# Bringing a patch of values to 120 partitions in one transfer per block, instead of one patch row of eight blocks to twelve

### Which function is being tuned?

```python
v = (xh @ vp_w.T + vp_b).reshape(n, h, w, c)          # values: 8 images, 64 x 64 pixels, 256 channels
offset, mask = om[..., :2 * P], om[..., 2 * P:3 * P]  # for 8 groups of 32 channels, 9 points each
acc  = corner(y0, x0, wy0 * wx0) + corner(y0, x1, wy0 * wx1)
acc += corner(y1, x0, wy1 * wx0) + corner(y1, x1, wy1 * wx1)   # bilinear sampling of v
out = jnp.einsum('nglpc,nglp->nglc', acc, mask)
x = x + (out @ op_w.T + op_b)                         # transposed back to channels first
```

### Which lines change?

A load of `V` used to bring one row of the patches of eight neighbouring blocks: 12 partitions, ten apart, 8 KB each. Now it brings the whole patch of one block: 120 neighbouring partitions, 1 KB each. A block row takes eight transfers of 120 KB instead of ten of 96 KB. The order of the patch pixels on the partitions turns from column by column to row by row, and the selection matrix and its offsets follow.

```diff
-        V_IMG = [16 * RH * sum(len(strips[s]) for s in range(k, NS, 2)) for k in range(2)]
+        V_IMG = [16 * NBX * sum(len(strips[s]) for s in range(k, NS, 2)) for k in range(2)]
...
                 for i, by in enumerate(strips[s]):
-                    for r in range(RH):
-                        corner = v_pad[n, BH * by + r, 0, 0:1]
-                        src = bass.AP(corner.tensor, corner.offset, [[C, RW], [BW * C, NBX], [1, C]])
-                        sp.dma_start(V[r:r + RH * (RW - 1) + 1:RH, s % 2, NBX * i:NBX * (i + 1)], src) \
+                    for bx in range(NBX):
+                        corner = v_pad[n, BH * by, BW * bx, 0:1]
+                        src = bass.AP(corner.tensor, corner.offset, [[WP * C, RH], [C, RW], [1, C]])
+                        sp.dma_start(V[:, s % 2, NBX * i + bx], src) \
                             .then_inc(v_in[s % 2], 16)
...
-                    at = (BW - 1) * RH + BH - 1 - (px * RH + py)
+                    at = (BH - 1) * RW + BW - 1 - (py * RW + px)
...
-                    pe.wait_ge(v_in[s % 2], n * V_IMG[s % 2] + 16 * RH * sum(len(strips[k]) for k in range(s % 2, s + 1, 2)))
+                    pe.wait_ge(v_in[s % 2], n * V_IMG[s % 2] + 16 * NBX * sum(len(strips[k]) for k in range(s % 2, s + 1, 2)))
...
-    last = (BW - 1) * RH + BH - 1
+    last = (BH - 1) * RW + BW - 1
...
-            select[TAPP * g + tap, last + tap % 5 * RH + tap // 5] = 1
+            select[TAPP * g + tap, last + tap // 5 * RW + tap % 5] = 1
```

### What did one profiled run look like?

How to read it: one execution, slowest core, us unless ns; L and a number is a source line. 1 busy time by engine, 2 the same in 40 slices (tenths; PEclk the granted TensorE clock), 3 DMA queues, 4 the chain that set the end, 5 groups by cost and what they waited for, 6 DMA issues and landing times. The chain is left out here.

```text
span 5263.0 us, 97727 instructions
## 1 busy us (share of the span) xinstructions
PE 4287.1 (81%) x33714; PEld 3502.9 (67%) x33714; DVE 2861.7 (54%) x5709; ACT 2160.4 (41%) x3576; POOL 1319.9 (25%) x1234
## 2 busy tenths in 40 slices
PE   6899899897468888888877759999999999998323
PEld 4666676665346666566577658888888888887222
DVE  1699999999623333233366664545455555544222
ACT  1344444443311111111122236666665666665222
POOL 1144454445501111111155530000000000001655
PEclk8999999998756776677755559999999999999555
DMA  2444545443177777778444444434343434342777
GB/s 91 127 154 153 158 158 162 149 155 106 61 165 188 188 184 186 180 183 195 129 142 143 139 139 138 136 134 141 129 145 125 149 125 149 125 143 95 253 239 249
DMA packets 529756, 803.94 MB, mean 153 GB/s; under 512 B 51802, under 2 KB 381372, under 8 KB 524340
## 3 DMA queue, kind: packets, MB, share of 16 engines
q1 hardware_dynamic: 421764, 497.21, 32.2%
q0 software_dynamic: 54000, 171.49, 9.7%
q10 hardware_dynamic: 53696, 131.29, 8.6%
HBM read 502.35 MB, written 297.47 MB: 152 GB/s over the span
## 5 line engine op out<-in xcount | busy, mean ns | idle before, releaser
L1525 DVE TENSOR_TENSOR h_split<-HM,h_split 128x512 fp32r<-128x512 f32 x568 | 386.9, 692 | 554.5 <-ACT h_split L1489 554.5
L1427 PE MATMUL psY<-w_split,h_split 128*128 128x256 f32 x2272 | 640.9, 282 | 0.0
L1428 PE MATMUL psY<-w_split,h_split 128*128 128x256 f32 x2272 | 635.0, 279 | 0.0
L1429 PE MATMUL psY<-w_split,h_split 128*128 128x256 f32 x2272 | 635.0, 279 | 0.0
L1507 ACT ACTIVATE HM<-psH,b_sb 128x512 f32<-128x512 f32 x568 | 389.1, 685 | 564.6 <-PE psH L1429 555.6
L429 DVE SCALAR_TENSOR_TENSOR psF<-XL,dw_sb,psF 128x512 f32<-128x512 f32 x768 | 548.6, 751 | 12.8 <-PE psF L391 12.1
L1427 PE MATMUL psH<-x_split,w_split 128*128 128x512 f32 x1136 | 455.7, 401 | 57.8 <-ACT HM L1507 49.3
L760 PE MATMUL psA<-KT,SEL 96*128 96x96 bf16 (+2 forms) x3072 | 484.4, 325 | 10.6 <-DMA KT<-taps_t 10.4
L652 DVE COPY A<-psA 120x384 f32<-120x384 f32 (+2 forms) x384 | 197.2, 514 | 519.5 <-PE psA L760 519.1
L1414 POOL DMA_DIRECT2D ye<-Y x71 | 54.1, 762 | 1657.5 <-DVE Y L1552 1610.1
L1429 PE MATMUL psH<-x_split,w_split 128*128 128x512 f32 x1136 | 447.1, 394 | 0.0
(11 more groups left out here) (173 smaller groups left out, 8338.9 us busy)
## 6 DMA issues: line engine op xcount, KB each, us to landing
w_sb<-in_w SPq DMA_DIRECT2D x142, 1024.0 KB, 8.1
V<-v_pad SPq DMA_DIRECT2D x880, 96.0 KB
taps_t<-KB SPq DMA_DIRECT2D x64, 768.0 KB, 3.7
KT<-taps_t ACTq DMA_DIRECT2D x144, 288.0 KB, 7.4
xe<-zero ACTq DMA_DIRECT2D x40, 1024.0 KB
p_XR<-xe SPq DMA_DIRECT2D x71, 512.0 KB, 4.7
ye<-Y POOLq DMA_DIRECT2D x71, 512.0 KB, 4.7
X<-in_x SPq DMA_DIRECT2D x64, 512.0 KB, 4.9
```

Source lines behind the costliest of these rows:

```text
L1427: nc.tensor.matmul(out, a[0], b[0], start=start, stop=False)
L1428: nc.tensor.matmul(out, a[0], b[1], start=False, stop=False)
L1429: return nc.tensor.matmul(out, a[1], b[0], start=False, stop=stop)
L1525: return nc.vector.tensor_tensor(part, whole, high, ALU.subtract)
```

### How long did it take before?

| | |
|---|---|
| median of the timed runs | 5248.24 us (5247.68 to 5253.66, 3 runs) |
| the profiled execution, its own time | 5264.63 us |
| its span | 5263.0 us |
| mean granted TensorE clock over the span | 0.817 |
| TensorE matmul, busy | 4287.1 us (81%) |
| VectorE, busy | 2861.7 us (54%) |
| ScalarE, busy | 2160.4 us (41%) |
| loads of `V` | 880 transfers of 96 KB |
| first and last small matmul on `V` | 1502.7 and 2591.0 us |

### What did the forecast say?

The prediction took V's loads on full transfer engines, two per image on TensorE's path, as the bound; 4.5 us more per load, 16 x 4.5 = 72 us, gave 5320 us, between 5195 and 5385.

### Faster or slower?

Faster: a run takes 0.59% less time than it did.

| | before | changed |
|---|---|---|
| median of the timed runs | 5247.96 us (4 runs) | 5218.62 us (4 runs, 5213.19 to 5221.63) |
| ratio to before, 95% interval | | 0.9941 [0.9924, 0.9958] |
| the profiled execution's span | 5263.0 us | 5220.0 us |

The account below looks back on a forecast made before the run.

Parts of the forecast that it names:

- the step from the fullest engine to the length of a load: V loads, sampling stage: ten 12 KB shares put 288 KB per strip on the busiest engine, not 240; load 4.5 us longer.
- A V packet takes 62 ns: V's load queue: 62 ns per packet kept for the new shape, so 48 more per engine and load cost 3 us.
- Two loads per image lie on the path, whole: Sampling stage: V loads of 39 and 50 us per 141 us image set the pace; changes count sixteen times, once more at start.
- the prediction's sum: Whole sampling stage: each load's change counted sixteen times, 16 x 4.5 = 72 us slower.
- Fewer issues help little: V loads: fewer issues gain little, since the transfer engines are full, 0.98 busy at 255 GB/s while TensorE waits.
- The rival that was named: V loads: 120 partitions over sixteen engines, 180 KB each per strip, some 4 us shorter, about 5190 us; faster by over 0.2%: 0.30.

### Why was the prediction wrong?

The outcome first. The changed kernel is 0.6% faster (5218.62 against 5247.96 us) because a packet of `V` holds a transfer engine for less time: 60.5 ns per KB instead of 70.0, repeated in second executions at 60.7 and 69.5. The first load of `V` takes 37.0 us instead of 41.6. After it TensorE stands still at the seven image starts and inside rows, until the later of two has arrived: `V` (at a start only), or a 16 KB piece of TensorE's own program. These waits fall from about 99 us to about 79 (means of two executions each). Those two terms are about 25 of the 29 us measured. In the larger one two executions of one kernel lie 4 and 21 us apart, so its size is rough; in the kernel with one block per transfer in column order, of the same speed, the same waits were 80.7 us. How it divides is open: by what came last, the part for `V` was 15.2 and 20.5 us before and 2.1 and 6.1 after, and the part for the program, 85.9 and 76.8 against 66.4 and 83.0, overlaps.

But one block per transfer in twelve shares, from the same number of transfers, measured a ratio to the kernel before of 0.9947 [0.9928, 0.9966] against 0.9941 for ten. So the step from the fullest engine to the length of a load failed as well: at the measured prices that engine has 288 KB x 60.5 ns = 17.4 us of `V` per strip of three block rows against 240 x 70.0 = 16.8, and the first load still became 4.6 us shorter.
- **"A V packet takes 62 ns": the step that failed.** The number was right for the kernel before (70.0 ns per KB without the 4-byte packets in the count), and was carried to a shape that writes SBUF in another way, where it measured 60.5 ns per KB. The row itself held the price; nothing in it said that it would stay. That the destination by itself can move it was shown by changing the twelve destination partitions of the old transfer from ten apart to neighbours: 70.0 became 108.7 ns per KB and the kernel 2.4% slower, with source, shares and count unchanged and each issue shorter (0.32 us instead of 0.79). Ten partitions twelve apart, the source in 1 KB pieces 8 KB apart as before, gave 59.9 ns.
- **Which partitions meet is not settled.** The Trainium skill (SBUF — State Buffer, Door 1: The DMA port swizzle) says that groups of four partitions, and those 32 higher, share a port. By it the twelve neighbours use three ports, twelve shares ten apart often put pairs on one port (10 and 40, 30 and 60, 70 and 100), and ten shares twelve apart never do when they move in step. That is the order of the measured 108.7, 70.0 and 59.9 ns. But the twelve shares of one block in column order start ten apart too, each over ten neighbouring partitions, and measured 62.4 ns: moving in step they would meet as often as before, so the rule does not give this one. No run here shows the ports themselves.
- **"Two loads per image lie on the path, whole": wrong for most of the second.** The wait of 13.79 us at the start of an image was read as the load of `V`, though the profile marks it "issue". `V` had landed 6.30 us before it ended, and it ends 1.35 us after a 16 KB piece of TensorE's program has come; of the seven starts in that execution two waited for `V`. With TensorE's loop written out, so that it need not jump back, the waits at the seven image starts of the kernel before fell from 73.8 to 30.7 us and the time to a ratio of 0.9952 [0.9937, 0.9968]. The Trainium skill (Runtime: NRT & Kernel Launch, Instruction fetch mechanics) says that a taken branch breaks the sequential prefetch; the trace agrees: two pieces follow each of the six jumps back, none the seventh start, and waits of 6 to 15 us stood behind the jumps in the kernel before. The other wait, 1.62 us at strip 2, is gone. With the first load's 4.6 us taken sixteen times and once more, the prediction's sum would have given 78 us; 29 came out.
- **"Fewer issues help little": right here.** With the issue of the changed kernel slowed until SyncE had less spare time than in the kernel before (181 against 228 us waited), the ratio was still 0.9944 [0.9922, 0.9965]. It does bind further on: with 36 issues per strip TensorE waited 151.7 us for `V` instead of 48.2, and one issue of 1.56 us per transfer made the kernel 2.9% slower.
- **The rival that was named** (all sixteen engines, a load some 4 us shorter, 5190 us) had the right sign by the wrong mechanism; that the first load did become 4.6 us shorter is luck, since it has ten engines and not sixteen.

Open stays what the 42 us consist of by which the changed kernel leads when TensorE's loop is written out in both (waits and first load make 14 of the 36 us in the profiled executions), and how much the issue gave when it was shared: three in ten of the old kernel's loads issued by ScalarE gained 0.44%, but that also moved `V` to two queues and shortened its packets on SyncE's queue to 65.8 ns per KB.

### What carries over to other kernels?

Price a changed transfer by which destination partitions its shares write at the same time, not by bytes and shares alone, and compare the engine time per KB of the queue before and after. A wait marked "issue" at the head of a loop can be a wait for the program, as it was here: look for the instruction packets that end just before it, and try the loop of the engine that sets the pace written out, which together with this change and a shared issue made the kernel 1.7% faster (0.9828 [0.9815, 0.9840]). Profile both kernels twice before giving sizes to terms of 10 us.

### What did the runs show of the hardware?

- An issue of the load of `V` took 0.79 us on SyncE for destination partitions ten or twelve apart, and for 120 neighbours against a source of ten by twelve, but 0.32 us for twelve neighbouring partitions against a source of twelve by eight, for the same 96 KB. The number of pieces (80, 96 or 120) did not show in it.
- A 1 KB packet of `V` took 46 ns at the fifth percentile in every kernel; the median was 61 in the kernel before, 48 in the changed one and 98 with twelve neighbouring partitions.
- A 16 KB piece of the program took 1.2 us in the median once it ran (0.9 to 2.2). After a jump back the second began 2.1 to 6.3 us after the first had ended, and TensorE went on 1.2 to 1.7 us after the second where it did not wait for `V`.
- A semaphore increment on SyncE, 17 ns in the trace, cost some 60 ns each in a row of twelve.
